# A two-layer graph network: when edge rows are transposed and copied inside a half step of layer 1

**Trace summary.** How to read it: one execution, slowest core, us unless ns; L and a number is a source line. 1 busy time by engine, 2 the same in 40 slices (tenths; PEclk the granted TensorE clock), 3 DMA queues, 4 the chain that set the end, 5 groups by cost and what they waited for, 6 DMA issues and landing times.

```text
span 2983.2 us, 84499 instructions
## 1 busy us (share of the span) xinstructions
PE 2291.7 (77%) x31810; PEld 2065.0 (69%) x31810; DVE 2070.6 (69%) x4538; ACT 1724.6 (58%) x3309; POOL 2110.5 (71%) x2188
## 2 busy tenths in 40 slices
PE   3457777788877877877525788888888888888887
PEld 3347777777777777766524678777777778787876
DVE  7668888888888888875413566666666666666655
ACT  1026666666666666666412466666666666666665
POOL 6677777777777777777457777766667667666774
PEclk7578888988889888898766899999999999999999
DMA  4235555555555555555333577676677667676773
GB/s 119 99 88 127 127 130 127 130 133 125 131 122 128 138 125 126 129 134 121 71 105 77 144 162 172 155 160 159 157 162 161 156 158 166 152 163 156 162 159 83
DMA packets 714681, 402.72 MB, mean 135 GB/s; under 512 B 573425, under 2 KB 678589, under 8 KB 714030
## 3 DMA queue, kind: packets, MB, share of 16 engines
q1 hardware_dynamic: 644648, 319.56, 41.8%
q0 software_dynamic: 69632, 77.73, 13.8%
HBM read 263.09 MB, written 133.99 MB: 133 GB/s over the span
## 4 chain that ended last, share of the span: by engine, by line
PE 44%; DVE 23%; ACT 13%; issue 10%; DMA 4%; POOL 4%; DVEq 1%; SPq 0%; ACTq 0%; POOLq 0%
PE psum L1458 21%; PE psum L1723 6%; DVE pick L1131 5%; ACT away L734 4%; ACT stage L758 4%; POOL rows L650 4%; DVE pick L1128 3%; PE psum L1503 3%; PE psum L1546 3%; DMA shared<-in_edge_attr 3%; DVE in_list L1086 3%; DVE onehot L967 2%; PE psum L1524 2%; DVE slot_pick L1114 2%; PE psum L1485 2%
## 5 line engine op out<-in xcount | busy, mean ns | idle before, releaser
L650 POOL DMA_INDIRECT rows<-in_x,src_idx x896 | 894.6, 998 | 299.0 <-issue 266.2
L650 POOL DMA_INDIRECT rows<-msg_table,src_idx x896 | 848.4, 947 | 321.6 <-issue 272.2
L758 ACT CAST stage<-psum 128x384 bf16<-128x384 f32 x1200 | 536.7, 477 | 601.0 <-PE psum L1503 589.0
L1503 PE MATMUL psum<-table,slot_pick 125*128 125x192 bf16 x2400 | 410.7, 254 | 292.3 <-ACT stage L758 206.7
L1458 PE MATMUL psum<-onehot,shared 128*64 128x96 f32 x4852 | 593.0, 289 | 45.2 <-ACT shared L765 39.5
L1458 PEld LDWEIGHTS psum<-onehot,shared 128*64 128x64 f32 x4852 | 528.6, 167 | 92.2 <-ACT shared L765 50.0
L1114 DVE TENSOR_SCALAR slot_pick<-psum,part_col 125x512 bf16<-125x512 f32 x600 | 446.5, 744 | 98.3 <-PE psum L1485 96.1
L981 DVE TENSOR_TENSOR acc<-acc,psum 64x48 f32 x832 | 165.3, 199 | 465.0 <-PE psum L1458 452.2
L1546 PE MATMUL psum<-slots,pick 100*128 100x64 bf16 x9216 | 475.6, 194 | 3.6 <-issue 1.4
L734 ACT ACTIVATE away<-psum,part 128x512 f32<-128x512 f32 x384 | 262.8, 684 | 292.8 <-DVE pick L1131 292.7
L1546 PEld LDWEIGHTS psum<-slots,pick 100*128 100x128 bf16 x9216 | 423.4, 99 | 9.8 <-issue 2.6
(11 more groups left out here) (148 smaller groups left out, 3348.2 us busy)
## 6 DMA issues: line engine op xcount, KB each, us to landing
slot_rows<-stage SPq DMA_DIRECT2D x600, 192.0 KB
slots<-slot_rows SPq DMA_DIRECT2D x192, 600.0 KB
shared<-in_edge_attr SPq DMA_DIRECT2D x207, 256.0 KB
rows<-in_x,src_idx POOLq DMA_INDIRECT x896
rows<-msg_table,src_idx POOLq DMA_INDIRECT x896
x_parts<-table SPq DMA_DIRECT2D x1, 4687.5 KB
table<-msg_parts SPq DMA_DIRECT2D x1, 4687.5 KB
msg_parts<-shared SPq DMA_DIRECT2D x47, 96.0 KB
```

The costliest lines, as they stand in the source:

```text
L650: pool.indirect_dma_start(out=rows[:, h, k * d:(k + 1) * d], out_offset=None, in_=from_table, in_offset=bass.IndirectOffsetOnAxis(ap=src_i ...
L758: nc.scalar.copy(stage[:, b, part * hop_f:(part + 1) * hop_f], hop_ps[n][at % 2]).then_inc(s.staged, 1)
L1503: last = nc.tensor.matmul(hop_ps[n][at % 2][:, i * d3:(i + 1) * d3], slot_pick[:, chunk % SLOTS, c * SLOT:(c + 1) * SLOT], table[:, chunk ...
```

**Starting point.**

- median of 3 runs: 2976.49 us (2966.21 to 2978.78)
- profiled execution: 2985.03 us, span 2983.2 us
- busy share: PE, DVE, ACT, POOL: 77%, 69%, 58%, 71%
- chain of waits that ended last: PE, DVE, ACT, DMA: 44%, 23%, 13%, 4%
- from 1700 to 2900 us (layer 1): PE, DVE, ACT, POOL busy: 1033.37, 766.36, 779.28, 845.52 us
- granted TensorE clock in that stretch: 0.93
- one `stage` copy on ScalarE (L758): 477 ns
- TensorE idle for `eat_copy` (L828) before L1723, same stretch: 52.4 us, 88 times

**Task.**

```python
def _L1_gnn_ref(node_features, edge_features, W_msg, b_msg, W_upd, b_upd, eps, src, tgt):
    src_feats = node_features[src]
    msg_in = jnp.concatenate([src_feats, edge_features], axis=-1)
    messages = jax.nn.gelu(msg_in @ W_msg + b_msg)
    agg = jax.ops.segment_sum(messages, tgt, num_segments=node_features.shape[0])
    h = (1.0 + eps) * node_features + agg
    out = jax.nn.gelu(h @ W_upd + b_upd)
    return out
x = _layernorm(x + _L0_gnn_ref(x, edge_index, ...))
x = _layernorm(x + _L1_gnn_ref(x, edge_attr_64, ..., src, dst))
```

**Change tried.** In `half_step1` of TensorE, the transposes of group `g + 2` go ahead of the second part of the even pick, and those of group `g + 3` move from behind hop turn 6 to behind hop turn 3. ScalarE's two copies move with them, behind stage turns 2 and 3. ScalarE makes the list one-hot `2m + 2` behind stage turn 5, where it was behind turn 4.

```diff
@@ ScalarE, half_step1
-                for k in (2, 3):
-                    stage_hops(1, j, k)
+                stage_hops(1, j, 2)
                 if g + 2 < n_groups:
                     eat_copy(g + 2)
-                stage_hops(1, j, 4)
+                stage_hops(1, j, 3)
+                if g + 3 < n_groups:
+                    eat_copy(g + 3)
+                for k in (4, 5):
+                    stage_hops(1, j, k)
                 if 0 <= m + 1 < n_e:
                     list_onehot(1, 2 * m + 2)
-                for k in (5, 6):
-                    stage_hops(1, j, k)
-                if g + 3 < n_groups:
-                    eat_copy(g + 3)
+                stage_hops(1, j, 6)
                 gelu(g + 1)
                 stage_hops(1, j, 7)
@@ TensorE, half_step1
                 do_hops(1, j, 2)
+                if g + 2 < n_groups:
+                    ea_turn(g + 2)
                 if m >= 0:
                     pick_rows(1, 2 * m, 1, picked_ps, False)
                 do_hops(1, j, 3)
-                if g + 2 < n_groups:
-                    ea_turn(g + 2)
+                if g + 3 < n_groups:
+                    ea_turn(g + 3)
                 do_hops(1, j, 4)
                 sum_messages(g)
...
                 do_hops(1, j, 6)
-                if g + 3 < n_groups:
-                    ea_turn(g + 3)
                 if m >= 0:
                     pick_rows(1, 2 * m + 1, 1, picked_ps, False)
```

**Estimate beforehand.** It took a loop of short waits through TensorE, VectorE and ScalarE to bound layer 1. 20 to 60 us gained over 96 half steps, less 20 to 40 for loads, left about 11 us: 2965 us, range 2915 to 3015.

**Effect.** The kernel now needs 0.56% less time.

| | before | after |
|---|---|---|
| median | 2976.31 us (2963.3 to 2984.94, 17 runs) | 2958.25 us (2953.99 to 2973.24, 17 runs) |
| ratio | | 0.9944, 95% interval 0.9931 to 0.9957 |
| profiled execution, span | 2985.03, 2983.2 us | 2956.53, 2954.7 us |

The kernel is 0.56% faster, 18 us by the medians. The page of the changed kernel: the granted clock in 40 slices, the chain that ended last by engine, and two of the costliest groups (count, then busy time, mean ns, idle time before them and what ended it).

What follows compares the result with a forecast made beforehand.

Steps and rivals of the forecast that it cites:

- Second round: Layer 1, list one-hot's end to next sum: 2.35 us falls to 0.7 to 1.2, gain 1.2 to 1.6 us.
- First round: Layer 1, list one-hot's end to sum: 0.69 us grows to about 1.75 with g + 3's transposes ahead, loss 1.0.
- Loads of edge rows: Layer 1, loads wanted earlier: new waits cost 0.2 to 0.4 us per half step, 20 to 40 us.
- the clock: TensorE's granted clock in layer 1: the prediction has no term for it.

**Why the prediction was right in its time and only in part of its reasons.**

The prediction said 2965 us, slightly faster; measured were 2958.25, a ratio of 0.9944. The main cause of the gain: ScalarE makes the list one-hot one place later. With that alone the kernel took 2892.32 us, 84 less than the 2976.31 of before. The edge rows' move gives most of it back: alone it took 3001.65 us, slower than before, and put on top of the later one-hot it costs 66 us; with the edge rows moved, the one-hot's place is worth 43.

A half step has two rounds, each from one sum of a group to the next. By its sum the prediction had the second round 1.4 us shorter, the first 1.0 longer, and 0.3 more for loads: -0.1 us per half step. Measured from 1700 to 2880 us were -1.41 and +1.12: -0.29.

- Second round, right. Said: 1.2 to 1.6 us less between the end of the one-hot and the next sum. Measured: 2.60 to 1.17 us. Some 0.6 of that belongs to the one-hot's place (one stage copy less ahead of the edge copy or Gelu, and a shorter edge product where the clock had been down), the rest to the edge copy and product that no longer stand there.
- First round, right in its cause and near in its size. Said: the transposes of g + 3 stand ahead of the sum and wait for the copy of g + 2 behind the one-hot, so 0.69 us grow to 1.75, a loss of 1.0, with load waits booked apart. Measured, load waits included: 0.77 to 2.24, a loss of 1.47. With the loads issued early, ordinary rounds (up to 8.5 us) have 1.84, a loss of 1.07. With the transposes of g + 3 put behind the sum, the gap fell to 1.10 us and the kernel took 2886.52 us.
- Loads of edge rows. Said: 0.2 to 0.4 us per half step for new waits, 20 to 40 us. The waits came: 61.0 us at the transposes from 1700 to 2800 us, 2.7 before. Part of that lies beside ScalarE's one-hot, which the next copy needs anyway. With the loads issued early the waits vanished and ordinary first rounds fell from 7.16 to 6.91 us, which is the size that was said; but waits of the hops for their `slots` rose from 9.1 to 24.5 us, seven rounds took 9.2 to 12.2 us, and the kernel took 2962.19 us, no less. So the term fits, but no run gives it back in time. With only the transposes of g + 2 early, on top of the later one-hot, the kernel took 27 us more.
- The step that failed: the clock, which the sum put at nothing, though the rows it was read from show one sum in 1.53 us and the next in 2.42. In 46 of 87 first rounds of the kernel before, the sum they start with ran slow; the granted clock was 0.93, after the change 0.99. The mean of that sum fell from 2.04 to 1.53 us. Against that 0.51 stand 0.17 us by which the one-hot starts later after its sum, not in the prediction either. With the two gaps, -1.43 and +1.47, this gives the net of 0.3 us per half step. That the clock is what kept the change from coming out even is argued from these rounds, not shown by a run: products that kept TensorE busy in the kernel before raised the clock to 0.97 and gave 0.9988 of the time, interval 0.997 to 1.0005, but left 20 of 46 slow sums.

That 2965 came so near 2958.25 is in part luck: the clock's 0.51 us was missing, and the first round lost more than was said. And the change was costed as one piece, which hid that its small part earns and its large part spends.

**What to carry to other kernels.**

In this loop of short waits, work that ScalarE did while it waited was free, and the same work behind the wait was paid for: one stage copy of 0.48 us moved ahead let the edge product start 0.36 us sooner, and with what the clock gave back the kernel gained 84 us, more than by the whole change. Look for such work in every engine's list. Transposes that share a bank with their own predecessor are as late as the copy between them; put such a pair's second half where the chain runs on other engines. A load that the chain of waits names (DMA went from 4% to 13% of the span here) is not yet worth moving: look at what the next engine is doing at that time, and at which other load it overtakes. Cost each part of a change by itself before you add them up.

**What the runs showed of the hardware.**

TensorE's granted clock is part of the schedule. In 46 of 87 half steps of the kernel before it was down at the lower of its two levels for all or part of the sum of 16 products: in one of them the sum took 2.42 us for 1.53 and the edge product ahead of it 1.84 for 1.11, behind a wait of 1.77 us. The waits of TensorE ahead of that sum go with it but don't decide it: with one stage copy fewer in ScalarE's list behind the one-hot 9 such sums of 94 were left, though 51 of the 94 follow one wait of about 1.6 us or more. From 1700 to 2800 us the waits at the edge product are longer in total there (85.2 us for 46.3), and with those at the hop before it they are nearly as long (133.5 us for 143.9). What decides stays open.

ScalarE took its list in order: a copy whose input was ready at 2205.74 started at 2207.25, behind a one-hot and a stage copy. The Trainium skill says so too ("PSUM — Partial Sum Buffer", section "Engine vs sequencer instructions": the queues of ScalarE, VectorE and GpSimd are strict FIFO); by that rule, the trace agrees.
